# Front and first window of a gated delta-rule kernel: chunk loads among ScalarE's copies, projection pair by pair, the second chunk turned early, and the first systems solved on VectorE

## The chip, the cores and the metric

The kernel runs on one core of a Trainium2 chip. Its engines are TensorE (PE; its weight loads are PEld), VectorE (DVE), ScalarE (ACT), GpSimd (POOL) and SyncE (SP, which here only issues DMAs and waits). They run side by side and wait for one another by semaphores. The metric is the device time in microseconds of one execution, as the median of several runs.

## The reference

`x` is 8 sequences of 1024 tokens with 256 features, in float32. Layer normalization, an attention of the delta-rule kind with 16 heads of 16 features, a residual sum, and then a mixture of experts. Only the beginning of the first half matters for this change:

```python
x = x + attn(layernorm(x), ln_g, ln_b, w_qkvb, b_qkvb, w_out, b_out)
x = x + ffn(layernorm(x), ...)            # router, top 8 of 64 experts, shared expert

def attn(x, ...):                         # normalizes its input once more
    proj = normed @ w_qkvb + b_qkvb       # 256 -> 4 * 256
    q, k, v, beta = split(proj, 4); beta = sigmoid(beta)
    k = k / max(norm(k), 1e-6)            # per head
    def step(S, inp):                     # 1024 steps, S is 16x16 per sequence and head
        retrieval = S @ k_t
        S = S + outer(beta_t * (v_t - retrieval), k_t)
        return S, S @ q_t
    return x + scan(step) @ w_out + b_out
```

## The kernel before

The program is a series of blocks with a barrier between them: `front`, `scan`, `attn_out`, `route`, `experts`. In the scan the 128 partitions are the 8 x 16 pairs of sequence and head (the "lanes"); the 1024 steps are taken in 16 windows of 64 steps, and a window in 16 blocks of 4 steps. Before a window's blocks can run, its lanes (q, k, v, beta) must be in SBUF, its keys normalized, and for each block a small triangular system of 4 steps solved (`X`), which says how the four updates of a block depend on one another.

**`front`** (lines 123 to 273). Tokens are loaded in 8 chunks `xs[:, r]` of 128 steps by 8 sequences, 1 MB each. SP loads chunk 0 and the weights; ScalarE issues the loads of chunks 1 to 7 (line 187) and then takes two square roots (`roots`), which VectorE needs twice in its chain of small operations (`norms`). Both layer normalizations are folded into one scale `r12` and one `shift` per token. ScalarE then normalizes chunk 0 (`xh`), two sequences at a time; TensorE turns each pair (4 transposes into `tp`) and ScalarE copies it with gain and offset into `nT`, 2 copies a pair. When all four pairs have been turned, TensorE runs 16 groups of the projection (2 matmuls of 128x512 each, two records per matmul in the trace; `GROUPS`, four PSUM banks `pj`). VectorE adds the bias to each group (`stage`, line 240) and after each of the first 14 groups computes the statistics of 4 of the remaining 56 rows of tokens (line 208); then `norms` for these 56. SP stores a pair of groups whenever both halves are staged (lines 159 to 165): the lanes go to DRAM as steps 0 to 127, windows 0 and 1.

**`scan`, its beginning** (lines 276 to 958). SP loads window 0's lanes, then chunk 1 of x into `xw`, then window 1's lanes. ScalarE waits for the first, computes sigmoid (`beta`) and squares, the root of the keys' norms; VectorE sums the squares and scales the keys; GpSimd forms the products of key pairs (`pairs`: `gprod`, then `hprod`), TensorE adds them up (`sum_g`, `sum_h`), ScalarE copies the sum to `G`, and GpSimd solves the systems in 12 operations (`solve`). Meanwhile ScalarE normalizes `xw`, TensorE turns it half a chunk at a time, ScalarE copies, and TensorE begins to project window 2, since in each window the lanes of two windows later are projected beside the blocks. In a block VectorE goes `retrieve`, `reduce`, `apply_x` (waits for `x_ready` in a window's first block), `sum_x`, `expand` for two halves of the state; TensorE adds the update to the state in PSUM; ScalarE copies the state (`Sc`) and `u`; GpSimd multiplies the copied state with the queries (`sqp`) and `u` with `KQ` (`uq`). For windows 1 to 15 pairs and solve run on GpSimd inside the blocks of the window before.

The order of the work is written out by hand: each engine has its own list, and semaphore counts tie them together.

Of the kernel before, what the change touches and what calls it, by code (L numbers as in the profile page):

```python
# [7 lines left out]
ALU = mybir.AluOpType  # L8
# [55 lines left out]
def build(nc, x, ln_g, ln_b, w_qkvb, b_qkvb, w_out, b_out, router_w, w_gate, w_up, w_down, ws_gate_up,  # L64
# [6 lines left out]
    with ExitStack() as keep:  # L71
        def sb(name, shape, dt=F32):
# [11 lines left out]
                      for n in ("w_in", "v_in", "x_in", "added")}  # L84
# [26 lines left out]
def projection_buffers(nc, c):  # L111

    return {n: c.enter_context(nc.sbuf_tensor("pj_" + n, shape, F32)) for n, shape in (
        ("W", [P, KC, PROJ]), ("bias", [P, PROJ]), ("gain", [P, KC]), ("off", [P, KC]),
        ("nT", [P, 2, KC, B, P // 2]))}
# [7 lines left out]
def front(nc, m, w, x, ln_g, ln_b, w_qkvb, b_qkvb, lanes_dram):  # L123

    with ExitStack() as c:
# [3 lines left out]
        def sem(name):  # L129
# [4 lines left out]
        W, bias, gain, off, nT = (w[n] for n in ("W", "bias", "gain", "off", "nT"))  # L134
        xs, xh, stage, eps = sb("xs", [P, BT, B, D]), sb("xh", [P, B, D]), sb("stage", [P, B, PROJ]), sb("eps", [P, 1])
        tp = [c.enter_context(nc.psum_tensor(f"fr_tp{k}", [P, KC, 2, P], F32)) for k in range(2)]
        pj = [c.enter_context(nc.psum_tensor(f"fr_pj{k}", [P, GN], F32)) for k in range(NP)]
        (w_in, stat, chain, need_sqrt, have_sqrt, id0, xh_ready, tp_ready, nT_ready, pj_ready, staged) = map(sem, (
            "w_in", "stat", "chain", "need_sqrt", "have_sqrt", "id0", "xh_ready", "tp_ready", "nT_ready", "pj_ready",
            "staged"))  # L140
        x_in = [sem(f"x_in{k}") for k in range(3)]
        part, parts = (lambda r: (r + 3) // 4), (1, 4, 3)
# [3 lines left out]
        CHAIN = 14  # L146
# [29 lines left out]
        def _(act):  # L176
# [7 lines left out]
            act.wait_ge(x_in[0], 16)  # L184
            act.wait_ge(w_in, 64)
            for r in range(1, BT):
                act.dma_start(xs[:, r], chunk(r)).then_inc(x_in[part(r)], 16)
            roots(0, 0, B)
            act.wait_ge(chain, CHAIN)
            for b in range(B):  # L190
                act.activation(xh[:, b], xs[:, 0, b], ACT.Identity, bias=m["shift"][:, b:b + 1],
                               scale=m["r12"][:, b:b + 1]).then_inc(xh_ready, 1)
                if b % 2 == 1:
                    g = b // 2
                    act.wait_ge(tp_ready, g + 1)
                    for k in range(KC):
                        act.activation(nT[:, :, k, 2 * g:2 * g + 2, :].rearrange("p u b t -> p b u t"),
                                       tp[g % 2][:, k].rearrange("p b (u t) -> p b u t", u=2),
                                       ACT.Identity, bias=off[:, k:k + 1], scale=gain[:, k:k + 1]).then_inc(nT_ready, 1)
            roots(1, B, TILES)  # L200
# [1508 lines left out]
```

## Time and profile before

| | us |
|---|---|
| timed runs: median of 3 (lowest, highest) | 2292.44 (2290.63, 2294.47) |
| the profiled execution | 2304.29 |
| its span | 2302.2 |
| VectorE's first add in the projection starts | 43.72 |
| window 0's lanes: load issued | 80.10 |
| VectorE's first `apply_x` | 128.05 |

| engine | busy us | share of the span |
|---|---|---|
| TensorE matmul | 1827.9 | 79% |
| VectorE | 1687.5 | 73% |
| GpSimd | 1337.8 | 58% |
| ScalarE | 854.6 | 37% |

How to read the rows further down. A timeline row has start, length, engine, line, operation, output and inputs, and in brackets the idle time before and what ended it; where it stands for several instructions (x4), the length is that of the whole group. A `q` behind an engine's name means its queue of DMA issues. A row of busy times has the stretch and its length, then busy time with the count of instructions for TensorE, its weight loads, VectorE, ScalarE and GpSimd, the granted clock of TensorE (1.00 is full speed), the DMA engines' busy share, and GB/s. A row by form has the shapes, the count, total busy time and the mean in ns, and the idle time before. A row of one line has the shortest, median and longest duration in ns and the first and last start.

### The profile page before, as it was taken

The page shows a single profiled execution, that of the slowest core. Times are in us where ns is not written, and L with a number is a line of the kernel's source. Part 1 is how long each engine was busy: PE and PEld are TensorE (multiplying, and loading weights), DVE is VectorE, ACT ScalarE, POOL GpSimd, SP SyncE. Part 2 cuts the span into 40 slices and gives each one's busy share as a digit, 9 for nine tenths or more (in the row PEclk, how much of TensorE's full clock was granted, in tenths as well). Part 3 has the DMA queues.
Part 4 walks back from the last instruction along what each step waited for, and adds up shares of the span by engine and source line. Part 5 has one row for each costly group of instructions (what it writes and reads, how often), then busy time and mean ns, then how long its engine had stood idle before and what let it go on. Part 6 is the DMA issues. An engine that isn't in the chain of part 4 may idle for free. (4 is left out here: it accounts for less than half of the span.)

```text
span 2302.2 us, 39618 instructions
## 1 busy us (share of the span) xinstructions
PE 1827.9 (79%) x11264; PEld 1441.7 (63%) x11264; DVE 1687.5 (73%) x4120; ACT 854.6 (37%) x2355; POOL 1337.8 (58%) x1094
## 2 busy tenths in 40 slices
PE   3569989889889888888888897774689886677775
PEld 1357767767768677676677776663555554566664
DVE  3479998988989989989989999983544543545452
ACT  1234544544544544534444433225032321122221
POOL 0278778768678778777786787757000000455554
PEclk9789999999999999999999999997889998788888
DMA  6502122122120311311221211007352222577774
GB/s 198 139 19 74 38 74 74 38 66 64 48 75 23 89 57 38 92 57 38 83 58 35 74 28 46 10 1 226 99 145 78 77 75 72 129 171 176 171 177 80
DMA packets 281824, 190.69 MB, mean 83 GB/s; under 512 B 177712, under 2 KB 273072, under 8 KB 279600
## 3 DMA queue, kind: packets, MB, share of 16 engines
q1 hardware_dynamic: 262080, 162.33, 24.4%
q0 software_dynamic: 12288, 18.88, 4.8%
q10 hardware_dynamic: 7280, 7.34, 1.0%
q8 instruction: 85, 1.39, 0.2%
q14 instruction: 91, 0.75, 0.1%
HBM read 117.97 MB, written 70.55 MB: 82 GB/s over the span
## 5 line engine op out<-in xcount | busy, mean ns | idle before, releaser
L602 PE MATMUL sc_S<-sc_outer,ident 128*128 128x128 f32 x4096 | 590.0, 290 | 212.4 <-DVE sc_outer L928 174.2
L602 PEld LDWEIGHTS sc_S<-sc_outer,ident 128*128 128x128 f32 x4096 | 506.3, 195 | 361.2 <-issue 185.9
L827 POOL TENSOR_TENSOR sc_sqp<-sc_Sc,sc_lanes 128x1024 f32<-128x1024 f32 x256 | 518.2, 2024 | 141.6 <-ACT sc_Sc L513 138.0
L906 DVE TENSOR_REDUCE sc_DU<-sc_prod 128x32 f32<-128x544 f32 x512 | 370.8, 724 | 39.7 <-DVE sc_prod L894 37.2
L894 DVE TENSOR_TENSOR sc_prod<-sc_S,sc_lanes 128x512 f32<-128x512 f32 x512 | 351.2, 686 | 52.6 <-PE sc_S L602 31.0
L928 DVE TENSOR_TENSOR sc_outer<-sc_DU,sc_lanes 128x512 f32<-128x512 f32 x512 | 353.1, 690 | 17.1
L513 ACT COPY sc_Sc<-sc_S 128x128 f32<-128x128 f32 x512 | 191.6, 387 | 393.5 <-DVE sc_prod L894 393.1
L809 POOL TENSOR_TENSOR sc_uq<-sc_U,sc_KQ 128x256 f32<-128x256 f32 x256 | 196.9, 769 | 163.4 <-ACT sc_U L462 163.4
L609 PE MATMUL sc_OT<-ident,sc_sqp 128*128 128x128 f32 x2048 | 276.5, 280 | 0.0
L609 PEld LDWEIGHTS sc_OT<-ident,sc_sqp 128*128 128x128 f32 x2048 | 243.7, 146 | 0.0
L656 PE MATMUL sc_pj<-pj_W,pj_nT 128*128 128x512 f32 x448 | 237.5, 613 | 0.0
L462 ACT COPY sc_U<-sc_DU 128x64 f32<-128x64 f32 x256 | 54.5, 213 | 309.2 <-DVE sc_outer L928 309.1
L1504 POOL MEMSET ex_zero<- 128x1 f32 x1 | 0.1, 98 | 290.7 <-POOLq L57 290.7
L914 DVE TENSOR_TENSOR sc_xprod<-sc_X,sc_DU 128x128 f32<-128x128 f32 x512 | 141.9, 277 | 34.5 <-POOL sc_X L800 34.4
L923 DVE TENSOR_REDUCE sc_DU<-sc_xprod 128x32 f32<-128x128 f32 x512 | 148.3, 290 | 8.8
L1542 PE MATMUL ex_gu<-ex_xT,wgu 128*96 128x128 f32 x1024 | 148.9, 307 | 1.1 <-ACT ex_xT L1588 0.5
L1542 PEld LDWEIGHTS ex_gu<-ex_xT,wgu 128*96 128x96 f32 x1024 | 135.0, 187 | 6.9 <-issue 1.8
L1481 POOL DMA_INDIRECT out_dram<-ex_yw,ex_tok_cur x64 | 102.3, 1598 | 40.6 <-issue 40.6
L676 PEld LDWEIGHTS sc_GH<-sc_hprod,ident 128*128 128x128 f32 x512 | 77.3, 190 | 34.0 <-issue 34.0
L751 POOL TENSOR_TENSOR sc_hprod<-sc_lanes 128x1024 f32<-128x1024 f32 (+1 forms) x64 | 98.4, 1552 | 0.0
L1232 PE MATMUL rt_gu<-rt_shared_dn,rt_act_in 96*128 96x256 f32 x256 | 74.5, 455 | 21.5 <-DVE rt_act_in L1371 21.5
L1529 PE MATMUL ex_tp<-ident,ex_xg 128*128 128x128 f32 x128 | 29.7, 318 | 73.9 <-DMA ex_xg<-rows_dram,ex_tok_cur 73.8
(171 smaller groups left out, 2836.2 us busy)
## 6 DMA issues: line engine op xcount, KB each, us to landing
sc_lanes<-lanes_dram SPq DMA_DIRECT2D x16, 2048.0 KB, 8.0
lanes_dram<-sc_stage SPq DMA_DIRECT2D x112, 256.0 KB, 4.1
wgu<-in_L_ffn_w_gate_dram SPq DMA_DIRECT2D x64, 192.0 KB, 3.0
wgu<-in_L_ffn_w_up_dram SPq DMA_DIRECT2D x64, 192.0 KB, 3.5
wd<-in_L_ffn_w_down_dram SPq DMA_DIRECT2D x64, 192.0 KB, 3.7
rows_dram<-rt_rows SPq DMA_DIRECT2D x16, 640.0 KB, 3.4
scan_dram<-sc_ow SPq DMA_DIRECT2D x16, 512.0 KB, 4.3
x_again<-in_L_attn_x_dram SPq DMA_DIRECT2D x8, 1024.0 KB, 12.0
```

Source lines behind the costliest of these rows:

```text
L513: act.copy(Sc[:, i % RS, :, h * HI:(h + 1) * HI].rearrange("p j i -> p i j"), S[h][:, 0:HI * HD].rearrange("p (i j) -> p i j", j=HD)).then ...
L602: last = pe.matmul(S[h][:, 0:HI * HD].rearrange("p (i j) -> p i j", j=HD), m["ident"][:], outer[:, h, :, t, :], start=False, stop=t == MB ...
L609: return pe.matmul(OT[:, 0:P], piece.rearrange("p r t -> p (r t)"), m["ident"][:], start=start, stop=stop, is_transpose=True)
L656: last = pe.matmul(pj[:], nT[:, u, k, 2 * g:2 * g + 2, :].rearrange("p b t -> p (b t)"), by_head(W[:, k], half), start=False, stop=k == 1, ...
L809: pool.tensor_tensor(uq[:, g, :, r].rearrange("p s (t i) -> p s t i", i=HD), U[:, b % R].rearrange("p i (s o) -> p s o i", o=1) .broadcast ...
L827: pool.tensor_tensor(sqp[:, g, :, r].rearrange("p j (t i) -> p j t i", i=HD), Sc[:, b % RS].rearrange("p j (o i) -> p j o i", o=1) .broadc ...
L894: v.tensor_tensor(prod[:, b % 2, half[h], :, 0:HD], S[h][:, 0:HI * HD].rearrange("p (i o j) -> p i o j", o=1, j=HD) .broadcast_to([P, HI, ...
L906: v.tensor_reduce(diff[b % 2][:, h], prod[:, b % 2, half[h]], AX.X, ALU.add, negate=True).then_inc(step[h], 1)
L914: v.tensor_tensor(xprod[:, h], X[:, s, b, half[h], :].rearrange("p i (a b) -> p i a b", b=MB), diff[b % 2][:, h].rearrange("p i (o b) -> p ...
L923: v.tensor_reduce(Up[b % 2][:, half[h], :], xprod[:, h], AX.X, ALU.add).then_inc(u_ready, 1)
L928: v.tensor_tensor(outer[:, h], Up[b % 2][:, half[h], :].rearrange("p i (t o) -> p i t o", o=1) .broadcast_to([P, HI, MB, HD]), key, ALU.mu ...
L1542: last = pe.matmul(gu[d][0:FH, g * 2 + f, :], WGU[:, r, g, k, f * FH:(f + 1) * FH], xT[:, d, k, :], start=k == 0, stop=k == KC - 1)
```

## The change

ScalarE loads the square-root table on a small dummy operation at the start (`warm`). The normalization of chunk 0 moves from ScalarE to VectorE. ScalarE issues the load of chunk g + 1 behind the copies of pair g, and the loads of chunks 5 to 7 behind that of chunk 4. TensorE projects a pair as soon as it is turned, with the next pair's turn ahead of it. The statistics of chunk 1 get their own `norms` as soon as they are there; ScalarE then normalizes chunk 1 into `xw`, which is now a buffer of both blocks, TensorE turns its first half-chunk within `front`, around the last pair's projection, and ScalarE copies it over the half of `nT` that has been used. The remaining 48 rows have a third `norms`. In the scan the load, normalization and turns of chunk 1 are gone. ScalarE takes the squares ahead of the sigmoid. The 12 operations of window 0's solve run on VectorE, between its second `retrieve` and its first `apply_x`; the later windows' solves stay on GpSimd.

The diff, cut to its core:

```diff
@@ front, ScalarE
-            act.wait_ge(x_in[0], 16)
+            act.wait_ge(chain, 1)
+            act.activation(warm[:], eps[:], ACT.Sqrt)
+            roots(0, 0, B)
             act.wait_ge(w_in, 64)
-            for r in range(1, BT):
-                act.dma_start(xs[:, r], chunk(r)).then_inc(x_in[part(r)], 16)
-            roots(0, 0, B)
-            act.wait_ge(chain, CHAIN)
-            for b in range(B):
-                act.activation(xh[:, b], xs[:, 0, b], ACT.Identity, bias=m["shift"][:, b:b + 1],
-                               scale=m["r12"][:, b:b + 1]).then_inc(xh_ready, 1)
...
-            roots(1, B, TILES)
+            for g in range(PAIRS_OF_B):
+                copy_nT(g, 2)
+                load_chunk(g + 1)
+            for r in range(PAIRS_OF_B + 1, BT):
+                load_chunk(r)
+            roots(1, B, 2 * B)
+            act.wait_ge(chain, SECOND)
+            for b in range(B):
+                act.activation(xw[:, b], xs[:, 1, b], ACT.Identity, bias=m["shift"][:, B + b:B + b + 1],
+                               scale=m["r12"][:, B + b:B + b + 1]).then_inc(xw_ready, 1)
+            act.wait_ge(pj_ready, B)
+            for g in range(PAIRS_OF_B):
+                copy_nT(PAIRS_OF_B + g, 1)
+            roots(2, 2 * B, TILES)
@@ front, VectorE
+                    v.wait_ge(chain, CHAIN)
+                    for b in range(B):
+                        v.tensor_scalar(xh[:, b], xs[:, 0, b], r12[:, b:b + 1], shift[:, b:b + 1], ALU.mult, ALU.add
+                                        ).then_inc(xh_ready, 1)
...
+                        if i == 2 * B:
+                            v.wait_ge(stat, 2 * B)
+                            norms(B, 2 * B, 1)
             v.wait_ge(stat, TILES)
-            norms(B, TILES, 1)
+            norms(2 * B, TILES, 2)
@@ front, TensorE
+            turn(xh, xh_ready, 0, 0)
+            for g in range(PAIRS_OF_B):
+                if g + 1 < PAIRS_OF_B:
+                    turn(xh, xh_ready, g + 1, g + 1)
+                project(g)
+            for g in range(PAIRS_OF_B, B - 1):
+                project(g)
+            for g in range(2):
+                turn(xw, xw_ready, g, PAIRS_OF_B + g)
+            project(B - 1)
+            for g in range(2, PAIRS_OF_B):
+                turn(xw, xw_ready, g, PAIRS_OF_B + g)
@@ scan, SP
             load(0, 0)
-            load_x(1)
@@ scan, ScalarE
-            act.wait_ge(consts, 2)
-            begin(0, 0, 0)
-            norms(0)
-            put_v(0, 0)
-            for j in range(B):
-                normalize_x(1, j)
             act.wait_ge(pj_ready, 2)
             set_bias(0)
-            for g in range(PAIRS_OF_B):
-                copy_nT(0, 0, g)
+            act.wait_ge(consts, 2)
+            act.wait_ge(loaded[0], 17)
+            act.activation(sq[:], kind(0, k_), ACT.Square).then_inc(sq_ready, 1)
+            norms(0)
+            act.activation(beta[:, 0].rearrange("p n i a -> p n a i"), steps(0, b_, 0, MB), ACT.Sigmoid
+                           ).then_inc(beta_ready, 1)
+            put_v(0, 0)
+            act.wait_ge(beta_ready, 2)
             copy_g(0, 0)
@@ scan, TensorE
-            for g in range(PAIRS_OF_B):
-                turn_x_waits(0, g, 1)
-                turn_x(0, g)
+            pe.nop().then_inc(tp_ready, PAIRS_OF_B)
@@ scan, GpSimd
-            for k in range(3 * MB):
-                solve(0, 0, k)
@@ scan, VectorE
+            def first_solve():
...
+                v.wait_ge(G_ready, 3)
+                v.wait_ge(beta_ready, 2)
+                v.tensor_tensor(by, late(1), g(1), ALU.mult).then_inc(solved, 1)
+                v.tensor_tensor(N2[:], late(2), g(2), ALU.mult).then_inc(solved, 1)
+                v.tensor_tensor(N3[:], late(3), g(3), ALU.mult).then_inc(solved, 1)
...
+                for lag in range(1, MB):
+                    v.tensor_tensor(lag_of(X[:, 0], lag), lag_of(X[:, 0], lag), early(lag), ALU.mult
+                                    ).then_inc(x_ready if lag == MB - 1 else solved, 1)
...
                     retrieve(1)
+                    if first and b == 0:
+                        first_solve()
                     apply_x(0, at + 3)
```

The first place is ScalarE's list at the start of `front`; rows are of one kind of instruction each, x4 is a run of four. Before (`fr_xs` are the chunks, `fr_xh` the normalized one):

```order
L187 DMA fr_xs<-in_L_attn_x_dram 128x8x256 [waits fr_w_in,fr_x_in0]
L187 DMA fr_xs<-in_L_attn_x_dram 128x8x256 x6
L180 ACT_TABLE_LOAD
L180 ACTIVATE r<-var,fr_eps 128x8 [waits fr_need_sqrt]
L182 ACTIVATE r<-tmp,fr_eps 128x8 [waits fr_need_sqrt]
L191 ACTIVATE fr_xh<-fr_xs,shift,r 128x256 [waits fr_chain]
```

And now:

```order
L201 ACT_TABLE_LOAD
L201 ACTIVATE fr_warm<-fr_eps 128x1 [waits fr_chain]
L183 ACTIVATE r<-var,fr_eps 128x8 [waits fr_need_sqrt]
L185 ACTIVATE r<-tmp,fr_eps 128x8 [waits fr_need_sqrt]
L196 ACTIVATE pj_nT<-fr_tp,pj_off,pj_gain 128x2x2x64 [waits fr_tp_ready,fr_w_in]
L196 ACTIVATE pj_nT<-fr_tp,pj_off,pj_gain 128x2x2x64
L189 DMA fr_xs<-in_L_attn_x_dram 128x8x256
...
L196 ACTIVATE pj_nT<-fr_tp,pj_off,pj_gain 128x2x2x64 [waits fr_tp_ready]
L196 ACTIVATE pj_nT<-fr_tp,pj_off,pj_gain 128x2x2x64
L189 DMA fr_xs<-in_L_attn_x_dram 128x8x256 x4
L183 ACTIVATE r<-var,fr_eps 128x8 [waits fr_need_sqrt]
```

The roots stand ahead of all loads; the loads stand behind the copies of each pair, the last four in a row, and behind these four stands the root of chunk 1.

The second place is TensorE's list through `front`, before and now (`fr_tp` are turns, `fr_pj` is the projection):

```order
L261 MATMUL fr_tp<-ident,fr_xh 128x128 x16
L270 MATMUL fr_pj<-pj_W,pj_nT 128x512 x32
```

```order
L286 MATMUL fr_tp<-ident,fr_xh 128x128 x8
L298 MATMUL fr_pj<-pj_W,pj_nT 128x512 x4
L286 MATMUL fr_tp<-ident,fr_xh 128x128 x4
L298 MATMUL fr_pj<-pj_W,pj_nT 128x512 x4
L286 MATMUL fr_tp<-ident,fr_xh 128x128 x4
L298 MATMUL fr_pj<-pj_W,pj_nT 128x512 x20
L286 MATMUL fr_tp<-ident,pj_xw 128x128 x8
L298 MATMUL fr_pj<-pj_W,pj_nT 128x512 x4
L286 MATMUL fr_tp<-ident,pj_xw 128x128 x8
```

Two pairs are turned ahead of the first projection, and chunk 1's turns surround the last.

The third place is VectorE's list in the scan's first block, now (`sc_prod` is `retrieve`, `sc_DU` the sums, `sc_X` the systems, `sc_xprod` `apply_x`):

```order
L966 TENSOR_TENSOR sc_prod<-sc_S,sc_lanes 128x32x16 [waits sc_S_ready]
L931 TENSOR_TENSOR sc_X<-sc_beta,sc_G 128x256x3 [waits sc_beta_ready,sc_G_ready]
L932 TENSOR_TENSOR sc_N<-sc_beta,sc_G 128x512
L933 TENSOR_TENSOR sc_N<-sc_beta,sc_G 128x256
L935 TENSOR_TENSOR sc_T<-sc_X 128x512 [waits sc_solved]
L937 TENSOR_TENSOR sc_X<-sc_N,sc_T 128x256x2 [waits sc_solved]
L938 TENSOR_TENSOR sc_T<-sc_N,sc_X 128x256
...
L947 TENSOR_TENSOR sc_X<-sc_X,sc_beta 128x256x3 [waits sc_solved]
L947 TENSOR_TENSOR sc_X<-sc_X,sc_beta 128x256x2
L947 TENSOR_TENSOR sc_X<-sc_X,sc_beta 128x256
L986 TENSOR_TENSOR sc_xprod<-sc_X,sc_DU 128x128 [waits sc_x_ready,sc_step0]
```

Between the first and the last of these rows there was nothing before; the 12 operations stood in GpSimd's list behind its products.

## Rows read from the trace of the kernel before

**Rows 1.** Busy time of each engine in two stretches (columns: see above).

```profile
40.00:77.00 37.00, 29.46 (x65) 12.67 (x64) 31.70 (x87) 1.70 (x4) 0.00 (x0) 0.97 0.65 114
112.00:128.00 16.00, 4.28 (x32) 4.03 (x30) 0.00 (x0) 1.72 (x8) 15.14 (x13) 0.71 0.00 0
```

**Rows 2.** Timeline, ScalarE and VectorE, front: start, length, engine, line, operation, idle before.

```profile
10.37 14.54 ACTq L187 DMA_DIRECT2D fr_xs<-in_L_attn_x_dram  x7
28.23 1.09 ACT L191 ACTIVATE fr_xh<-fr_xs,shift,r 128x256 f32<-128x256 f32 x2 [0.67 <-DVE shift L224]
30.59 1.02 ACT L197 ACTIVATE pj_nT<-fr_tp,pj_off,pj_gain 128x256 f32<-128x256 f32 x2 [1.27 <-PE fr_tp L261]
...
26.56 0.20 DVE L216 RECIPROCAL r<-r 128x8 f32<-128x8 f32 x1 [16.30 <-ACT r L180]
28.43 0.17 DVE L228 TENSOR_SCALAR rs<-r 128x8 f32<-128x8 f32 x1
```

**Rows 3.** The seven chunk loads of line 187, and the fifth in the timeline.

```profile
L187 ACTq DMA_DIRECT2D fr_xs<-in_L_attn_x_dram x7: 443/2820/2937, 10.4 to 22.0; - x7
DMA to landing us min/median/max: 5.5/11.7/11.9
...
16.04 2.94 ACTq L187 DMA_DIRECT2D fr_xs<-in_L_attn_x_dram  x1
```

**Rows 4.** TensorE and VectorE in the projection: timeline, and one microsecond of it.

```profile
39.05 1.12 PE L261 MATMUL fr_tp<-ident,fr_xh 128*128 128x128 f32 x4 [2.09 <-ACT fr_xh L191]
39.96 10.62 PE L270 MATMUL fr_pj<-pj_W,pj_nT 128*128 128x512 f32 x20
...
47.54 0.67 DVE L240 TENSOR_TENSOR fr_stage<-fr_pj,pj_bias 128x512 f32<-128x512 f32 x1
70.38 1.27 DVE L240 TENSOR_TENSOR fr_stage<-fr_pj,pj_bias 128x512 f32<-128x512 f32 x2
...
47.00:48.00 1.00, 1.00 (x4) 0.52 (x3) 1.00 (x3) 0.00 (x0) 0.00 (x0) 1.00 0.24 39
```

**Rows 5.** Timeline of SP's queue: the scan's first load.

```profile
80.10 0.35 SPq L384 DMA_DIRECT2D sc_lanes<-lanes_dram  x1
```

**Rows 6.** Timeline up to the first solved system, and one microsecond of TensorE's sum.

```profile
87.93 1.28 ACT L448 ACT_TABLE_LOAD   x1 [12.68 <-DMA sc_lanes<-lanes_dram]
91.04 1.05 ACT L450 ACTIVATE sc_sq<-sc_lanes 128x1024 f32<-128x1024 f32 x1
...
95.88 3.72 POOL L751 TENSOR_TENSOR sc_gprod<-sc_lanes 128x768 f32<-128x768 f32 x3 [15.13 <-issue]
99.56 6.00 POOL L751 TENSOR_TENSOR sc_hprod<-sc_lanes 128x1024 f32<-128x1024 f32 x4
111.62 1.74 POOL L770 TENSOR_TENSOR sc_X<-sc_beta,sc_G 128x768 f32<-128x768 f32 x1 [6.07 <-ACT sc_G L498]
...
106.61 4.65 PE L667 MATMUL sc_GH<-sc_gprod,ident 128*128 128x96 f32 x32
107.00:108.00 1.00, 1.00 (x6) 1.00 (x6) 0.00 (x0) 0.00 (x0) 0.00 (x0) 0.50 0.00 0
...
128.05 0.29 DVE L914 TENSOR_TENSOR sc_xprod<-sc_X,sc_DU 128x128 f32<-128x128 f32 x1 [30.23 <-POOL sc_X L800]
```

**Rows 7.** Durations by form on VectorE and GpSimd; one scaling beside a product.

```profile
L868 DVE TENSOR_TENSOR sc_lanes<-sc_lanes,sc_inv 128x1024 f32<-128x1024 f32 x16 | 19.5, 1216 | 0.0
L1358 DVE TENSOR_TENSOR rt_ex<-rt_ex,rt_mask 128x256 f32<-128x256 f32 x16 | 6.8, 426 | 0.5
L827 POOL TENSOR_TENSOR sc_sqp<-sc_Sc,sc_lanes 128x1024 f32<-128x1024 f32 x256 | 518.2, 2024 | 141.6 <-ACT sc_Sc L513 138.0
...
L862 DVE TENSOR_SCALAR sc_inv<-sc_inv x16: 181/773/787, 93.7 to 1403.8; 128x64 f32<-128x64 f32 x16
...
149.86 0.78 POOL L809 TENSOR_TENSOR sc_uq<-sc_U,sc_KQ 128x256 f32<-128x256 f32 x1 [1.61 <-ACT sc_U L462]
149.91 0.78 DVE L862 TENSOR_SCALAR sc_inv<-sc_inv 128x64 f32<-128x64 f32 x1
```

More of the change, by code:

```diff
@@ L200, in _, with load_chunk, copy_nT @@
-            roots(1, B, TILES)
+            def load_chunk(r):
+                act.dma_start(xs[:, r], chunk(r)).then_inc(x_in[part(r)], 16)
+            def copy_nT(at, halves):
+                act.wait_ge(tp_ready, at + 1)
+                g = at % PAIRS_OF_B
+                for k in range(KC):
+                    act.activation(nT[:, 0:halves, k, 2 * g:2 * g + 2, :].rearrange("p u b t -> p b u t"),
+                                   tp[g % 2][:, k, :, 0:halves * HT].rearrange("p b (u t) -> p b u t", u=halves),
+                                   ACT.Identity, bias=off[:, k:k + 1], scale=gain[:, k:k + 1]).then_inc(nT_ready, 1)
@@ L248, in _, with turn @@
                         i += 1
+                        if i == 2 * B:
+                            v.wait_ge(stat, 2 * B)
+                            norms(B, 2 * B, 1)
             v.wait_ge(stat, TILES)
-            norms(B, TILES, 1)
+            norms(2 * B, TILES, 2)
         @block.tensor
         def _(pe):
-            pe.wait_ge(id0, 2)
-            for g in range(B // 2):
-                pe.wait_ge(xh_ready, 2 * g + 2)
-                if g >= 2:
-                    pe.wait_ge(nT_ready, 2 * (g - 1))
+            def turn(source, ready, g, at):
+                pe.wait_ge(ready, 2 * g + 2)
+                if at >= 2:
+                    pe.wait_ge(nT_ready, 2 * (at - 1))
@@ L259, in _, with project @@
                 for b in range(2):
                     for k in range(KC):
-                        last = pe.transpose(tp[g % 2][:, k, b], xh[:, 2 * g + b, k * P:(k + 1) * P], m["ident"][:])
+                        last = pe.transpose(tp[g % 2][:, k, b], source[:, 2 * g + b, k * P:(k + 1) * P], m["ident"][:])
                 last.then_inc(tp_ready, 1)
-            pe.wait_ge(w_in, 64)
-            for q in range(GROUPS):
-                g, half = q // 2, q % 2
-                pe.wait_ge(nT_ready, 2 * (g % 4 + 1))
-                if q >= NP:
-                    pe.wait_ge(staged, q - NP + 1)
-                for j in range(KC):
-                    last = pe.matmul(pj[q % NP][:], nT[:, g // 4, j, 2 * (g % 4):2 * (g % 4) + 2, :]
-                                     .rearrange("p b t -> p (b t)"),
-                                     by_head(W[:, j], half), start=j == 0, stop=j == KC - 1)
-                last.then_inc(pj_ready, 1)
+            def project(g):
+                u, pair = g // PAIRS_OF_B, g % PAIRS_OF_B
+                pe.wait_ge(nT_ready, 2 * (pair + 1))
+                for half in range(2):
+                    q = 2 * g + half
+                    if q >= NP:
+                        pe.wait_ge(staged, q - NP + 1)
+                    for j in range(KC):
+                        last = pe.matmul(pj[q % NP][:], nT[:, u, j, 2 * pair:2 * pair + 2, :]
+                                         .rearrange("p b t -> p (b t)"),
+                                         by_head(W[:, j], half), start=j == 0, stop=j == KC - 1)
+                    last.then_inc(pj_ready, 1)
@@ L289, in sem @@
             return sems[-1]
-        W, bias, gain, off, nT = (w[n] for n in ("W", "bias", "gain", "off", "nT"))
+        W, bias, gain, off, nT, xw = (w[n] for n in ("W", "bias", "gain", "off", "nT", "xw"))
         HT = P // 2
@@ L951, in _ @@
                 normalize(0, 0, k)
-            window(0, 0)
+            window(0, 0, first=True)
             window(1, 1)
```

58 lines of the change are left out of this document (39 added, 19 removed).

## The prediction, made blind

> **What bounds the kernel now.** I read the engines' busy time by stretch first, then the timeline up to 166 us, then the waits, the chunk loads, and durations by form. The change ends at the first solved block, so only the first 128 us matter, and the question is which wait ends last there. The reader is to see two long idle spells of VectorE. The first: its chain of small operations was ready for a square root at about 10.3 us, and the reciprocal behind that root starts at 26.56 after 16.30 us idle, because ScalarE first issued seven chunk loads (14.54 us) and then loaded a table [rows 2]. After that VectorE sets the pace of the projection: 31.70 of 37 us busy [rows 1]; from the add at 47.54 to the one at 70.38 there are 12 steps of 1.90 us, each one add and four statistics, while TensorE is done earlier [rows 4]. The second: VectorE waits 30.23 us, until 128.05, for the system solved on GpSimd [rows 6], which runs 15.14 of the last 16 us [rows 1]. Behind 128 us the blocks follow one another by data, so what is won before moves the end by the same amount.
>
> **Part 1, the front.** ScalarE's table load now runs ahead of the data and its loads are gone from ahead of the roots. The reciprocal moves from 26.56 to about 10.26 + 0.4 = 10.7, and what waits for the shift from 28.23 to 12.3. Eight normalizations move to VectorE. No row has that form. A 128x256 product of two inputs costs VectorE 0.43 [rows 7], two such normalizations cost ScalarE 1.09 [rows 2]; I take 0.4 each, with 0.2 (the shortest scaling, [rows 7]) and 0.55 as bounds. Only the first pair is waited for, so either end moves under 0.4 us. Pair 0 is ready at 13.1, turned in 1.1 [rows 4] and copied in 1.02 [rows 2]: projection starts at 15.3 instead of 39.96. The order was four turns, then 16 groups; now pair 1 is turned ahead of pair 0's projection, which lies beside pair 0's copy and costs nothing.
>
> TensorE's pace: 20 of the 128x512 records took 10.62 us from 39.96, while from 47 to 48 four ended in 1 us at granted clock 1.00 (0.43 each) [rows 4]. 20 x 0.43 = 8.5, so about 4.9 records went at half pace, until 44.1, 5.0 us after its uninterrupted work began at 39.05. I carry that over: slow until 13.1 + 5.0 = 18.1. Pair 0 (8 records): 3.3 slow, 4.7 quick, ends 20.1. Turn of pair 2: 0.6, 20.7. Pair 1: 8 x 0.43, 24.1. Turn of pair 3: 24.7. Its copy ends at 25.8.
>
> Now the new wait. Behind that copy ScalarE issues chunks 4 to 7, and only then takes the roots of chunk 1, for which VectorE stands still. Queued behind VectorE's wait are all later adds, and behind them TensorE (four banks) and SP's stores. Seven issues took 14.54 us, the shortest 0.44 and the median 2.82; the first load landed 5.5 us after its issue, at 15.9, and the fifth issue could start at 16.04 [rows 2, 3]. I read this as: a fourth load in flight is only taken when the first has landed. Chunk 3 (issued at 21.7) is still in flight at 25.8, so the last of four issues ends when chunk 4 has landed, 5.5 us on: 31.3. Bounds: four at 0.44, 1.8 us; four at 2.94, 11.8 us. From the root, 0.3 ahead of the reciprocal at 26.56, to the end of the last small operation at 28.6 is 2.4 us [rows 2], so the third add starts at 33.7; before, the same add started at 47.54. Gain 13.8, with bounds 17.5 and 7.5.
>
> Hidden: from there VectorE has the same 12 steps of 1.90 and the same tail, as chunks 5 to 7 are wanted only at the ninth add (45 us) and land by 31.3 + 11.7 = 43. ScalarE's eight normalizations of chunk 1 (4.3 us) and its copies lie beside VectorE's adds. TensorE gets 16 more transposes (2.2 us ahead of the last pair); it needs 1.71 us for a group that VectorE takes 1.90 to empty, and has several groups' lead by the banks. If that cover went, at most these 2.2 us would show. SP's tail (last stores and barriers, from the last add's end at 71.65 [rows 4] to the next block's load at 80.10 [rows 5]) hangs on the last add and moves with it, to 66.3.
>
> **Part 2, first load to first solved system.** I count from the landing, 87.9 [rows 6], as L. GpSimd's pair products began at L+8.0. Square now stands ahead of the sigmoid, which takes table load and sigmoid (87.93 to 91.04, 3.1 us) off: L+4.9. ScalarE's late table load and sigmoid (again some 3.1 us), and a copy of 1024 elements that I take to be no dearer, begin once the norms' root is out, about L+2.8, and end by L+9; the products hide them. TensorE's turns of x and first projection, which held the sum over products from 99.6 to 106.61, are done ahead. The sum starts at L+4.9+3.7+0.1 = L+8.7. It took 4.65 us, part of it at clock 0.50, where six records ended per us [rows 6]; starting from rest, all 32 go at that pace: 5.3 us, and the copy of G ends at L+14.4 (the solve's start was 111.62, L+23.7). Bounds for the sum: 4.65 and 9.3.
>
> The solve is 12 operations: two of 768, four of 512, six of 256 elements. No row has them on VectorE. 1024 elements with both inputs in SBUF cost 1.216, 256 cost 0.426 [rows 7], which is 1.03 ns an element: 0.96, 0.69, 0.43. Sum 7.2, with nine hand-overs of 0.035: 7.5 us. GpSimd took 111.62 to 128.05, 16.4. Bounds: 7.0 (some overlap) and 16.4 (VectorE no quicker over these strides). I take 7.5, nearest to the rows of the same engine.
>
> Contention comes in here. The scaling of 64 elements on VectorE takes 181 to 787 ns; the one at 149.91 took 0.78 us, and beside it stands a GpSimd product that ran from 149.86 to 150.64 [rows 7]. So one engine can be held until the other is through. In the new order GpSimd finishes hprod at L+4.9+3.7+6.0 = L+14.6 and then takes the first state product sqp (2024 ns, [rows 7]) at about L+15, when ScalarE has copied the state: both in the middle of the solve. Held for both, VectorE loses 0.3 + 2.0 = 2.3; bounds 0 and 3. I take 2.3. The Trainium skill, in "SBUF — State Buffer", section "Who interferes with whom", states that a VectorE instruction with two SBUF inputs and a GpSimd instruction that reads SBUF exclude each other for their whole length. That is the form of all 12 solve operations, and by that rule the 2.3 stand; if it were only true of the scaling's form, the time would be 2.3 less. No row here shows a two-input product of VectorE beside GpSimd.
>
> First apply: L+14.4+7.5+2.3 = L+24.2 instead of 128.05 - 87.93 = L+40.1, gain 15.9. The first load no longer shares the queues with a load of x; between 0 and 0.8 us, I take 0.2. The second sums end by L+24 even at half pace, ahead of the first update (L+26), so they cost nothing. Behind it the block is as before.
>
> **Sum.** 13.8 + 15.9 + 0.2 = 29.9. The profiled execution took 2304.29 (span 2302.2), so it would take 2274.4. The median of the timed runs, 2292.44, is 11.85 under the profiled one; I take the same difference off it: 2262.5.
>
> **Rivals.**
>
> (a) No holding during the solve. For: no row of this form beside GpSimd. Against: the scaling's 0.78. 2260.2.
>
> (b) Issues behind single copies cost the short 0.44. For: the first ones did. Against: five of seven were near 2.9, the pace at which 1 MB moves. ScalarE is free 3.7 us sooner: 2258.8. The Trainium skill, "DMA: Bandwidth & Descriptors", section "Issuing engines are not separate DMA queues", calls the time to initiate a DMA usually small relative to the DMA itself; that would make this the outcome, while the rows here put most issues at the transfer's own length.
>
> (c) The solve's strided access makes VectorE as slow as GpSimd: +8.9, 2271.4. Against: the scaled keys' product, a broadcast over strides too, has the plain price of the form (1216 ns for 1024).
>
> (d) TensorE stays at half pace in the front, as the waits between its pieces have grown. Then a group takes 3.4 instead of 1.90 us: 12 x 1.5 = 18, plus 6 before the restart: the front loses 10 instead of gaining 14, total gain 6: about 2286. Against: VectorE's stop leaves it only one long gap, and it recovered within 5 us before.
>
> (e) Slower. The scan's loop now starts at another phase and is granted the low clock more often. Price: a block's update of the state has 16 records; at clock 0.50 six ended per us [rows 6], 2.7 us, at twice the clock 1.3, so up to 1.3 us more for a block. It decides from 23 more slow blocks of 256 (29.9/1.3). For: in the sum over products the clock was still low, and VectorE waits for each update. Against: nothing in the loop's order changes.
>
> That the change doesn't do what it says: the order of instructions shows it does, except that the loads issued "between" the copies are three; four stand in a row ahead of the roots.
>
> **How the numbers follow.** Forecast 0.48, (a) 0.17, (b) 0.12, (c) 0.08, (d) 0.06, (e) 0.03, no gain left by mishaps unnamed 0.02, other gains 0.04. (a) and (b) together give 2256.5. The range goes from 2255.5 to 2271: it holds the forecast, (a), (b) and nearly (c). 0.2% (4.6 us) is about what a measurement can tell from no change. Faster 0.95, same 0.02, slower 0.03.
>
> **What would show it.** First projection record at 15 to 16 us; ScalarE's four issues in a row, 5 to 6 us; VectorE idle until about 32 and the third add at 33 to 35; next block's load near 66; product pairs 5 us behind the landing; the solve 7.5 us plus a wait of 2 us in which one operation of 0.4 to 1 us reads as over 2; first apply 24 us behind the landing. Wrong if the third add comes after 38, or the solve takes over 12 us, or if the blocks behind 128 us take longer than before.

## The result and the profile after

| | before | changed |
|---|---|---|
| timed together, us: median (lowest, highest), 5 runs each | 2294.47 (2290.63, 2301.27) | 2274.35 (2273.31, 2279.49) |
| ratio of the two, 95% interval | | 0.9902 [0.9881, 0.9923] |
| the profiled execution | 2304.29 | 2274.35 |
| VectorE's third add in the projection starts | 47.54 | 35.07 |
| window 0's load issued | 80.10 | 67.51 |
| VectorE's first `apply_x` | 128.05 | 102.78 |
| `attn_out` starts | 1560.4 | 1535.5 |

The kernel is about 1% faster; a repetition further down gives 0.9893. The median lies 11.85 us above the forecast and 3.35 us above the range.

First the front. These are timeline rows of the changed kernel: ScalarE and its DMA queue, then VectorE, then TensorE.

```profile
10.44 0.30 ACT L183 ACTIVATE r<-var,fr_eps 128x8 f32<-128x8 f32 x1 [8.12 <-DVEq L231]
25.00 1.83 ACTq L189 DMA_DIRECT2D fr_xs<-in_L_attn_x_dram  x2
26.86 5.76 ACTq L189 DMA_DIRECT2D fr_xs<-in_L_attn_x_dram  x2
32.67 0.30 ACT L183 ACTIVATE r<-var,fr_eps 128x8 f32<-128x8 f32 x1 [6.66 <-issue]
...
12.52 2.67 DVE L247 TENSOR_SCALAR fr_xh<-fr_xs,r,shift 128x256 f32<-128x256 f32 x8
19.06 0.69 DVE L262 TENSOR_TENSOR fr_stage<-fr_pj,pj_bias 128x512 f32<-128x512 f32 x1 [3.59 <-PE fr_pj L298]
33.00 0.20 DVE L233 RECIPROCAL r<-r 128x8 f32<-128x8 f32 x1 [8.31 <-ACT r L183]
35.07 0.69 DVE L262 TENSOR_TENSOR fr_stage<-fr_pj,pj_bias 128x512 f32<-128x512 f32 x1
57.92 1.27 DVE L262 TENSOR_TENSOR fr_stage<-fr_pj,pj_bias 128x512 f32<-128x512 f32 x2
...
15.66 4.98 PE L298 MATMUL fr_pj<-pj_W,pj_nT 128*128 128x512 f32 x8 [0.32 <-ACT pj_nT L196]
```

ScalarE's first root is at 10.44, not 26.2, and TensorE's projection begins at 15.66 instead of 39.96 [rows 4]. Then comes the new stall: behind the last copy the issues of chunks 4 to 7 run until 32.6, the root of chunk 1 follows at 32.67, and VectorE's reciprocal had waited 8.31 us for it. From the third add at 35.07 on, the steps have the old length: 12 of them bring VectorE to 57.92, 1.90 us each.

Then the way to the first solved system: SP's loads, ScalarE's squares, GpSimd, TensorE's sum, VectorE.

```profile
67.51 8.08 SPq L427 DMA_DIRECT2D sc_lanes<-lanes_dram  x2
...
75.31 1.06 ACT L617 ACTIVATE sc_sq<-sc_lanes 128x1024 f32<-128x1024 f32 x1 [3.54 <-DMA sc_lanes<-lanes_dram]
...
80.13 3.75 POOL L793 TENSOR_TENSOR sc_gprod<-sc_lanes 128x768 f32<-128x768 f32 x3 [11.96 <-issue]
91.46 2.77 POOL L869 TENSOR_TENSOR sc_sqp<-sc_Sc,sc_lanes 128x1024 f32<-128x1024 f32 x1 [1.63 <-ACT sc_Sc L555]
...
83.94 6.66 PE L711 MATMUL sc_GH<-sc_gprod,ident 128*128 128x96 f32 x32 [8.33 <-POOL sc_gprod L793]
...
90.92 1.54 DVE L931 TENSOR_TENSOR sc_X<-sc_beta,sc_G 128x768 f32<-128x768 f32 x1 [8.09 <-ACT sc_G L540]
92.32 2.46 DVE L932 TENSOR_TENSOR sc_N<-sc_beta,sc_G 128x512 f32<-128x512 f32 x1
95.35 1.09 DVE L935 TENSOR_TENSOR sc_T<-sc_X 128x512 f32<-128x512 f32 x1
97.95 0.43 DVE L940 TENSOR_TENSOR sc_N<-sc_N,sc_T 128x256 f32<-128x256 f32 x1
99.66 3.02 DVE L947 TENSOR_TENSOR sc_X<-sc_X,sc_beta 128x768 f32<-128x768 f32 x3
102.78 0.29 DVE L986 TENSOR_TENSOR sc_xprod<-sc_X,sc_DU 128x128 f32<-128x128 f32 x1
```

The products start 4.8 us behind the landing, with which the squares start (8.0 before, [rows 6]); the sum over them takes 6.66 us, not 4.65. In the solve, look at two kinds of rows. Line 932 (512 elements) reads 2.46 us, and GpSimd's product beside it 2.77 where it takes 2.02 elsewhere [rows 7]. And line 935, also 512 elements with nothing beside it, reads 1.09 where my interpolation had 0.69.

### The profile page after: what moved, and what is told of

It is laid out like the page before. It is cut to its first block and busy times, and to the rows that moved or that the text cites. A ratio compares the mean times of both kernels' runs of the same rounds, so it can differ in the third digit from the quotient of the medians.

```text
span 2272.6 us, 39635 instructions
## 1 busy us (share of the span) xinstructions
PE 1823.1 (80%) x11264; PEld 1439.0 (63%) x11264; DVE 1700.3 (75%) x4155; ACT 850.1 (37%) x2348; POOL 1323.7 (58%) x1082
## 5 line engine op out<-in xcount | busy, mean ns | idle before, releaser
L653 PE MATMUL sc_OT<-ident,sc_sqp 128*128 128x128 f32 x2048 | 271.7, 277 | 0.0
L653 PEld LDWEIGHTS sc_OT<-ident,sc_sqp 128*128 128x128 f32 x2048 | 238.8, 144 | 0.0
L1092 PE MATMUL ao_ps<-ao_w_out_sb,ao_oT 128*128 128x256 f32 x256 | 63.6, 410 | 33.1 <-DMA ao_oT<-scan_dram 32.4
```

The source lines that it names most:

```text
L653: return pe.matmul(OT[:, 0:P], piece.rearrange("p r t -> p (r t)"), m["ident"][:], start=start, stop=stop, is_transpose=True)
```

## The experiments

All runs were compared with the kernel before on the same chip. As executions differ by several microseconds, I read each mechanism from marks of the trace and use the timed ratios only for the whole. Five of the changes below (the state product held back, the packed tiles, both versions with zeros, the loads ahead of everything) were executed only once, under the profiler, and have no ratio.

### The two kernels once more

No edit. The changed kernel:

> The changed kernel, unaltered, to see how far its executions differ. Theory A: the change moves everything behind the first solved block by 25 us (first apply 128.05 to 102.78, the block attn_out 1560.4 to 1535.5 in the two traces); what else lay between the two profiled executions (4.5 us in route, 1.9 in experts) is spread from one execution to the next, and my subtraction of 11.85 us from the profiled time was the error. Then attn_out starts again at 1535 +- 1, the blocks behind it take some 730 to 750 us and differ between executions by up to 6 us, and the ratio comes out near 0.989. Rival B: some 5 us are given back behind the scan whatever the execution: ratio 0.991 or above, with blocks behind the scan longer than 742 us on average in the changed kernel than in the one before.

The kernel before:

> The kernel before, unaltered, profiled and timed once more. Theory A: first apply again at 128.0, attn_out again near 1560.4; route and experts together differ from the first trace (291.3 and 353.3 us) by some us, down to 5 or 10 less, as the profiled 2304.3 lay 10 above the timed runs. Rival B: route and experts are again 644.6 us within 1 us, and the profiled time again near 2304.

The timed ratio of the changed kernel was 0.9893 [0.9871, 0.9915]; that of the kernel before against itself 0.9989 [0.9971, 1.0008]. The 17 timed executions of the kernel before ranged from 2292.80 to 2313.37 us, with a median of 2301.95. Marks of the trace and the lengths of the later blocks, read from four traces, in us (a length goes from a block's start to the next one's; the expectations count `route` from the end of `attn_out` to its own last instruction, which is some 1.5 us less):

| | before, first | before, again | changed, first | changed, again |
|---|---|---|---|---|
| VectorE's third add starts | 47.54 | 47.61 | 35.07 | 33.67 |
| VectorE's first `apply_x` | 128.05 | 128.38 | 102.78 | 101.47 |
| `attn_out` starts | 1560.4 | 1560.4 | 1535.5 | 1534.4 |
| `attn_out` takes | 95.9 | 95.7 | 97.3 | 97.0 |
| `route` takes | 292.6 | 289.4 | 288.5 | 292.2 |
| `experts` takes | 353.3 | 349.9 | 351.4 | 349.0 |
| profiled execution | 2304.29 | 2297.44 | 2274.35 | 2274.26 |

Theory A held. The kernel before repeats its marks up to the end of the scan within 0.4 us, the changed one within 1.4 us, and the change is worth 25 to 27 us there. So a mark of a single run can be 1.4 us off. The start of `attn_out` is the weaker of the two last marks: over all thirteen traces it comes 1430.0 to 1433.0 us behind the first apply. Behind the scan `route` and `experts` differ by 2 to 4 us each between executions of one and the same kernel.

`attn_out` is 1.1 to 1.6 us longer in the changed kernel, and TensorE's granted clock goes with it. TensorE stands idle in the block and then starts again; these are the busy times from 32 to 40 us behind the block's start, for the kernel before, the changed kernel, and the last run below (36 zeros together with the other changes):

```profile
1592.40:1600.40 8.00, 6.70 (x24) 5.69 (x25) 3.09 (x9) 8.00 (x18) 8.00 (x13) 0.73 0.20 66
1567.48:1575.48 8.00, 6.58 (x17) 5.35 (x18) 1.94 (x5) 8.00 (x17) 8.00 (x12) 0.55 0.20 74
1554.66:1562.66 8.00, 6.93 (x26) 5.91 (x27) 3.44 (x9) 8.00 (x17) 8.00 (x13) 0.75 0.21 61
```

In the three traces with a mean clock of 0.72 to 0.75 there the block takes 95.6 to 95.9 us, in the other ten, with 0.54 to 0.56, 97.0 to 97.7. What decides which of the two it gets is not shown.

The profiled execution of the kernel before was not above the timed ones by a fixed amount: the second was 2297.44, below the median of 2301.95.

### Chunk 1's root ahead of the last loads

```diff
-            for r in range(PAIRS_OF_B + 1, BT):
-                load_chunk(r)
             roots(1, B, 2 * B)
+            for r in range(PAIRS_OF_B + 1, BT):
+                load_chunk(r)
...
-        part, parts = (lambda r: min(r, (r + 4) // 3)), (1, 1, 3, 3)
+        part, parts = (lambda r: r), (1,) * BT
```

> Chunk 1's root stands ahead of the loads of chunks 5 to 7 on ScalarE, and each chunk has its own semaphore. Theory: the 8.3 us that VectorE idled in the front were ScalarE's blocked issues (1.83 and 5.76 us). Then the root starts at about 26.4 instead of 32.67, VectorE's third add at about 28.8 instead of 35.07, and everything behind moves 5 to 6.3 us, less what chunk 2 to 4 come late (chunk 4 lands near 30, and is wanted at about 36). Rival: the adds then wait for the data or TensorE instead, gain under 2 us.

ScalarE and its queue, then VectorE:

```profile
26.38 0.29 ACT L183 ACTIVATE r<-var,fr_eps 128x8 f32<-128x8 f32 x1
27.41 5.22 ACTq L189 DMA_DIRECT2D fr_xs<-in_L_attn_x_dram  x3
...
26.71 0.20 DVE L233 RECIPROCAL r<-r 128x8 f32<-128x8 f32 x1 [1.87 <-ACT r L183]
28.78 0.69 DVE L262 TENSOR_TENSOR fr_stage<-fr_pj,pj_bias 128x512 f32<-128x512 f32 x1
```

The root came at 26.38, the three loads were issued from 27.41 on, where the second root starts, and the third add started at 28.78, 6.3 us sooner than in the first trace of the changed kernel and 4.9 sooner than in the second. `attn_out` started at 1529.8, 4.6 to 5.7 us sooner than in the two traces of the changed kernel; the ratio was 0.985 [0.9825, 0.9876]. So 6.4 of the 8.31 us that VectorE had waited were ScalarE's blocked issues; the 1.87 us that are left are a wait for the last pair's copies, which still stand ahead of the root. Neither data nor TensorE was close behind, but here each chunk has its own semaphore, and in the changed kernel chunks 2 to 4 share one.

### The chunk loads ahead of everything

```diff
-            roots(0, 0, B)
+            act.wait_ge(x_in[0], 16)
             act.wait_ge(w_in, 64)
+            for r in range(1, BT):
+                load_chunk(r)
+            roots(0, 0, B)
             for g in range(PAIRS_OF_B):
                 copy_nT(g, 2)
-                load_chunk(g + 1)
-            for r in range(PAIRS_OF_B + 1, BT):
-                load_chunk(r)
```

> The seven chunk loads stand ahead of ScalarE's first root again, as before the change; the early table load and all else stay. Theory: the issues block ScalarE from 10.4 to 24.9, so the first root comes at 24.95 instead of 10.44 and VectorE's first add at 33.6 instead of 19.06; but chunk 1's root then waits for nothing (8.3 us less), so the third add comes at 41.1 instead of 35.07: of the front's gain of 12.5 us 6 are the loads', and the rest is the pairwise projection, the early table and VectorE's normalization. Rival: with the data early and the issues gone from behind, it all comes out within 2 us of the changed kernel.

```profile
10.51 14.49 ACTq L189 DMA_DIRECT2D fr_xs<-in_L_attn_x_dram  x7
...
33.12 0.69 DVE L262 TENSOR_TENSOR fr_stage<-fr_pj,pj_bias 128x512 f32<-128x512 f32 x1 [3.03 <-PE fr_pj L298]
42.36 0.69 DVE L262 TENSOR_TENSOR fr_stage<-fr_pj,pj_bias 128x512 f32<-128x512 f32 x1
```

The first add came 14.1 us later than in the changed kernel, the third 7.3 us later (42.36), a little more than forecast; against the changed kernel's second trace it was 8.7. Against 47.54 before the change, the front keeps 5.2 of its 12.5 us without the move of the loads; 7.3 are the move's. `attn_out` started at 1542.1.

### The first solve back on GpSimd

```diff
             for k in range(2 * MB - 1):
                 pairs(0, 0, k)
+            for k in range(3 * MB):
+                solve(0, 0, k)
             window(0, 0)
...
-            window(0, 0, first=True)
+            window(0, 0)
```

> The 12 operations of the first solve are back on GpSimd behind its products, all else as changed. By the trace the solve and its wait took 11.86 us on VectorE (90.92 to 102.78) and 16.43 on GpSimd before. Theory: first apply at 91.0 + 16.4 = 107.4, 4.6 us later than in the changed kernel. By the blind sum (7.5 plus 2.3) it would be 6.6. Rival: with VectorE's half of the gain gone nothing changes, since TensorE's second sum or a load is late next: under 1 us.

GpSimd's first solve operation and VectorE's first apply:

```profile
90.97 1.74 POOL L812 TENSOR_TENSOR sc_X<-sc_beta,sc_G 128x768 f32<-128x768 f32 x1 [0.25 <-ACT sc_G L540]
...
107.41 0.29 DVE L988 TENSOR_TENSOR sc_xprod<-sc_X,sc_DU 128x128 f32<-128x128 f32 x1 [23.68 <-POOL sc_X L842]
```

The apply came at 107.41, 16.44 us behind the start of the solve; in the changed kernel it was 11.86. Moving the solve is thus worth 4.6 us (16.44 - 11.86), not the 6.6 of my sum. `attn_out` started at 1538.0, 2.5 to 3.6 us later; where the rest of the 4.6 went is not shown, but this is within the 3 us by which the distance between the two marks varies. The ratio, 0.9896 [0.9873, 0.9920], can't tell this from the changed kernel's.

### GpSimd's first state product held back

```diff
             for k in range(2 * MB - 1):
                 pairs(0, 0, k)
+            pool.wait_ge(x_ready, MB + 1)
             window(0, 0)
```

> GpSimd's first state product is held until VectorE's first solve is done, all else as changed. In the changed kernel the solve's second operation (512 elements, line 932) read 2.46 us while that product ran from 91.46 to 94.23, itself 2.77 instead of 2.02. Theory (the two engines exclude each other): the second operation falls to 0.7 to 0.9 us, the product to 2.02, and the first apply comes 1.6 to 1.8 us sooner after the solve's start (11.86 us, to about 10.1). Rival: the 2.46 is the price of this operation's broadcast and strides; then it stays and only the product moves.

VectorE, then GpSimd:

```profile
90.50 1.55 DVE L932 TENSOR_TENSOR sc_X<-sc_beta,sc_G 128x768 f32<-128x768 f32 x1 [7.37 <-ACT sc_G L540]
91.89 0.68 DVE L933 TENSOR_TENSOR sc_N<-sc_beta,sc_G 128x512 f32<-128x512 f32 x1
93.13 1.11 DVE L936 TENSOR_TENSOR sc_T<-sc_X 128x512 f32<-128x512 f32 x1
100.59 0.29 DVE L987 TENSOR_TENSOR sc_xprod<-sc_X,sc_DU 128x128 f32<-128x128 f32 x1
...
100.57 2.02 POOL L869 TENSOR_TENSOR sc_sqp<-sc_Sc,sc_lanes 128x1024 f32<-128x1024 f32 x1 [10.43 <-DVE sc_X L948]
```

With nothing beside it the 512-element operation took 0.68 us instead of 2.46, and the product, now behind the solve, 2.02 instead of 2.77. The solve and its waits took 10.09 us (90.50 to 100.59), 1.77 less. The two engines had excluded each other. That is the rule of the Trainium skill, "SBUF — State Buffer", section "Who interferes with whom", on a VectorE instruction with two SBUF inputs beside a GpSimd instruction that reads SBUF; this run agrees, with 2.46 against 0.68 us.

### The solve in packed tiles

```diff
-                v.tensor_tensor(by, late(1), g(1), ALU.mult).then_inc(solved, 1)
+                v.tensor_tensor(N1[:], late(1), g(1), ALU.mult).then_inc(solved, 1)
...
-                v.tensor_tensor(T2[:], by[..., 1:3], by[..., 0:2], ALU.mult).then_inc(solved, 1)
+                v.tensor_tensor(T2[:], N1[..., 1:3], N1[..., 0:2], ALU.mult).then_inc(solved, 1)
...
+                for lag, whole in ((1, N1), (2, T2), (3, N3)):
+                    v.tensor_tensor(lag_of(X[:, 0], lag), whole[:], early(lag), ALU.mult
```

> The first solve works in packed tiles and writes its results to X, whose rows are strided, only in the last three operations; same counts of operations and elements. In the changed kernel the operations that touch X cost 1.0 to 1.1 us for 512 elements and 0.56 to 0.59 for 256, the one between packed tiles 0.43. Theory (strides cost, 2.5 us of the solve's excess over my sum): 512 falls to 0.7, 256 to 0.43, the solve by about 2 us, to 9.8. Rival: the price is that of the operation whatever the layout; no change over 0.3 us.

```profile
90.73 0.96 DVE L931 TENSOR_TENSOR sc_N<-sc_beta,sc_G 128x768 f32<-128x768 f32 x1 [8.46 <-ACT sc_G L541]
94.68 0.69 DVE L935 TENSOR_TENSOR sc_T<-sc_N 128x512 f32<-128x512 f32 x1
98.00 1.50 DVE L947 TENSOR_TENSOR sc_X<-sc_N,sc_beta 128x768 f32<-128x768 f32 x1
99.34 1.03 DVE L947 TENSOR_TENSOR sc_X<-sc_T,sc_beta 128x512 f32<-128x512 f32 x1
100.92 0.29 DVE L986 TENSOR_TENSOR sc_xprod<-sc_X,sc_DU 128x128 f32<-128x128 f32 x1
```

The first operation (768 elements) fell from 1.54 to 0.96, the 512-element one of line 935 from 1.09 to 0.69: exactly my interpolation. Those that still write X kept 1.50 for 768 and 1.03 for 512. The solve took 10.19 us, 1.67 less. So 1.7 us of its excess over the sum were the layout of X, whose elements of one lag stand 20 bytes apart (five floats). The last three operations still write X, and what they cost above the packed price (1.0 us, by my interpolation) was not tested. The same page of the Trainium skill, "SBUF — State Buffer", states in its section "Specifications (TRN2)" that each access that crosses to a new 16-byte line pays a penalty; rows that fit are these two, 1.09 against 0.69.

### TensorE kept busy ahead of the sum

```diff
             for k in range(AHEAD):
                 project(0, 0, k)
+            for k in range(20):
+                pe.matmul(GH[:, 0:P], m["ident"][:], zero[:], start=True, stop=True)
             sum_g(0, 0, HD)
```

> Twenty matmuls of zeros by the identity stand between TensorE's first projection and its sum over products, in a bank that the sum overwrites; all else as changed. The sum took 6.66 us at granted clock 0.50 in the changed kernel. Theory: with TensorE kept busy the clock stands at 1.00 when the products are ready, the sum takes 2.7 to 3.5 us, and G comes 3 to 3.9 us sooner; as GpSimd still runs its products for q until 89.8, the solve's first operations are held by them, and the first apply gains only 1.5 to 3.5 us. Rival: the clock does not rise on such work, or the added matmuls end behind the products (they would have to take over 8.3 us), and the apply is as before or later.

TensorE's zeros and its sum, and the microsecond before the sum (the third figure from the end is the granted clock):

```profile
76.50 5.12 PE L760 MATMUL sc_GH<-sc_zero,ident 128*128 128x128 f32 x40
85.17 6.66 PE L711 MATMUL sc_GH<-sc_gprod,ident 128*128 128x96 f32 x32 [3.55 <-POOL sc_gprod L795]
...
84.00:85.00 1.00, 0.00 (x0) 0.00 (x0) 0.09 (x1) 0.65 (x1) 1.00 (x2) 0.67 0.00 0
```

No gain: the work ended at 81.62, 3.55 us ahead of the products, the clock had begun to fall (0.67 from 84 to 85 us), and the sum took 6.66 us at 0.50 again. The theory's condition, TensorE busy until the products are there, was not met. So a longer one:

```diff
-            for k in range(20):
+            for k in range(36):
```

> 36 instead of 20 matmuls of zeros ahead of the sum. With 20 they ended 3.55 us before the products were ready, the granted clock stood at 1.00 until 83 us and at 0.67 between 84 and 85, and the sum took 6.66 us at 0.50 as before. Theory: with the work reaching to within 0.5 us of the products (20 matmuls took 5.12 us, 16 more some 3.2) the sum runs at clock 1.00, in 2.7 to 3.5 us; G comes 3.2 to 3.9 us sooner, GpSimd still has 2.6 us of its products for q to run, which hold VectorE's first two solve operations, and the first apply gains 1 to 3 us counted from the products' start (22.65 us in the changed kernel, 80.13 to 102.78). Rival: no gain, as the wait for GpSimd eats all of it.

TensorE, GpSimd's products for q and its first state product, VectorE, and one microsecond of the sum:

```profile
76.32 8.99 PE L760 MATMUL sc_GH<-sc_zero,ident 128*128 128x128 f32 x72
85.36 3.81 PE L711 MATMUL sc_GH<-sc_gprod,ident 128*128 128x96 f32 x32
...
85.25 7.12 POOL L795 TENSOR_TENSOR sc_hprod<-sc_lanes 128x1024 f32<-128x1024 f32 x4
92.32 2.47 POOL L871 TENSOR_TENSOR sc_sqp<-sc_Sc,sc_lanes 128x1024 f32<-128x1024 f32 x1
...
89.49 2.40 DVE L933 TENSOR_TENSOR sc_X<-sc_beta,sc_G 128x768 f32<-128x768 f32 x1 [5.20 <-ACT sc_G L540]
91.74 1.17 DVE L934 TENSOR_TENSOR sc_N<-sc_beta,sc_G 128x512 f32<-128x512 f32 x1
92.83 2.35 DVE L935 TENSOR_TENSOR sc_N<-sc_beta,sc_G 128x256 f32<-128x256 f32 x1
102.67 0.29 DVE L988 TENSOR_TENSOR sc_xprod<-sc_X,sc_DU 128x128 f32<-128x128 f32 x1
...
86.00:87.00 1.00, 1.00 (x12) 1.00 (x10) 0.00 (x0) 0.00 (x0) 1.00 (x1) 1.00 0.06 16
```

At clock 1.00 the sum took 3.81 us, 2.85 less. From the products' start to the first apply it was 21.15 us (81.52 to 102.67) against 22.65, a gain of 1.5 only. In absolute time this trace shows none (102.67 against 102.78 and 101.47), as its products started later, at 81.52. Where the rest of the 2.85 went stands in the rows: VectorE's first three operations read 2.40, 1.17 and 2.35 us (1.55, 0.68 and 0.60 with GpSimd idle), the first two beside the products for q, which took 7.12 instead of 5.99, the third beside the state product, which took 2.47 instead of 2.02. A speedup of the sum moves the solve into GpSimd's products, and the two hold each other.

### Together

> Together: chunk 1's root ahead of the last three loads (6.0 us in its own run), the state product held, the packed solve, TensorE kept busy. Theory: 6.0 + 1.7 + 2.0 + 1.5 to 3.5 = 11 to 13 us less than the changed kernel to the first apply (102.8 to about 90.5), and the same to the end: ratio near 0.984. Rival: the parts hide one another (the product for q ends the solve's wait, or the load of the lanes does): 8 us or less.

The first apply came at 94.23, 8.6 us sooner than in the changed kernel, less than the 11 to 13 expected: 5.4 from the front (products at 74.70 instead of 80.13), 3.5 from the solve (8.37 instead of 11.86 us), and -0.4 from a sum that took 7.03 us, as the zeros gave nothing here either. The ratio was 0.984 [0.9813, 0.9866].

> The four changes together with 36 matmuls. From the start of the products to the first apply the one with 20 took 19.53 us (74.70 to 94.23). Theory: 1 to 3 us less, ratio near 0.983 (0.984 before, the difference within the measurement). Rival: no difference.

GpSimd's first product and VectorE's first apply:

```profile
74.06 3.77 POOL L796 TENSOR_TENSOR sc_gprod<-sc_lanes 128x768 f32<-128x768 f32 x3 [12.04 <-issue]
...
91.92 0.29 DVE L989 TENSOR_TENSOR sc_xprod<-sc_X,sc_DU 128x128 f32<-128x128 f32 x1
```

17.86 us instead of 19.53 between the two, 1.7 less, as expected. The ratio was 0.9838 [0.9824, 0.9851], the best of all runs: 1.6% less than the kernel before, where the change alone gives 1.1%. The last step can't be told from the one before it by timing.

## Why the prediction was wrong

The direction was right and so were the waits that it named; the time was not in the range. Two steps failed, the base and the size of the gain, and an accident hid the second. Either alone would have left the time inside the range, which ends at 2271: with the base right and the gain of 29.9 it would have been 2269.7, with the gain right and the old base 2267.1.

**The step from the profiled time to the median.** "I take the same difference off it" was the larger error. Taking 11.85 us off the profiled execution puts the forecast on the median of three timed runs, 2292.44 - 29.9 = 2262.5, and gives that base no bounds. But it was a low draw: the two runs of the kernel before that were added beside the changed one took 2301.27 and 2298.81, the median of 17 later ones was 2301.95 (up to 2313.37), and the second profiled execution took 2297.44. From 2274.35 and the measured 25.3 us to the first apply the base comes out at 2299.6, 7.2 us above the one used; together with the 4.6 us below this is the error of 11.85 us. That the error equals the difference taken off is chance. `route` and `experts` alone bring 2 to 4 us each from one execution to another, while the range was made of the rivals of the change and held nothing for this.

**The sum of the terms was too large.** It said 29.9; the first apply moved from 128.05 to 102.78, 25.3, which is 4.6 less, and in the second pair of traces from 128.38 to 101.47, 26.9, which is 3.0 less. Term by term:

- Front, 13.8 forecast: 12.5 measured (third add at 35.07, forecast 33.7), and 13.9 in the second pair of traces (47.61 to 33.67). So this term held within what executions differ by. The first projection record came at 15.66 for 15.3, pair 3's copy ended at 26.0 for 25.8: these steps held. By the queue's rows two of the four issues took 1.83 us from 25.00 and the other two 5.76; from the copy's end they held ScalarE for 6.6 us instead of 5.5. My reading, that a fourth load in flight is only taken when the first has landed, gave a last issue that ends at 31.3; it ended at 32.6. Rival (b) fell: issues behind single copies did take 0.37 to 0.44 us, but the four in a row did not. The run with the root ahead of three of them shows that the stall was worth 4.9 to 6.3 us.
- The load alone on the queues, 0.2 forecast: 0. SP's load was issued at 67.51, and the squares began at 75.31, 7.8 us later, as before.
- Products 4.9 us behind the landing: 4.8.
- The sum over products, 5.3 forecast: 6.66 (5.78 to 7.04 over the seven traces of changed kernels without added zeros). I had read "six ended per us" from a window's count; a window counts every record that overlaps it. 32 records in 6.66 us are 4.8 per us.
- The solve, 7.5 forecast: about 10.1 without contention. Rival (c), strides, was half right: they cost 1.7 us here in the operations that the packed form frees, and the last three, which it does not free, still read 1.5, 1.03 and 0.59 for an interpolated 0.96, 0.69 and 0.43. This is the term that missed by most.
- The holding, 2.3 forecast: 1.77. It fell on the state product alone. With the sum late, GpSimd's products had ended at 89.83, before the solve began at 90.92. Rival (a), no holding, fell with the run that held the product back.

**An accident.** The forecast for the profiled execution was 2274.4, and it took 2274.35. That looks like a hit and is none: of the 29.9 us some 25 came from the change, 6.0 from `route` and `experts`, which were quicker in that one execution, and `attn_out` gave 1.4 back.

Rivals (d) and (e) fell: TensorE's groups never held VectorE up after the third add, and the windows behind the first have the same length in both kernels (87 to 92 us, window by window within 0.7 us). What (e) feared for the scan, another phase and the low clock, may be what `attn_out` shows, at 1.1 to 1.6 us. What was claimed of the hidden parts, ScalarE's late sigmoid, chunk 1's turns and SP's tail, held: the tail from the last add's end to the next load was 8.3 us (59.19 to 67.51), 8.45 before.

## What to carry to other kernels

An engine that issues large DMAs in a row can be blocked for most of their transfer (14.5 us for seven of 1 MB, 7.6 for four): put whatever others wait for ahead of them, and look for the next wait behind the one that is moved. Work that goes from GpSimd to VectorE is only as cheap as its layout, and GpSimd's own products beside it can hold it up (2.46 against 0.68 us). And before a few microseconds are forecast on two thousand, take the base from several executions, and compare marks inside the trace ahead of the part that varies.

## What the hardware showed that I had not expected

- The first loads issued from ScalarE took 0.37 to 0.44 us each when they stood alone. Of the four in a row the first two took 1.83 us and the last two 5.76; three behind a root took 5.22.
- A two-input product on VectorE costs 0.69 us for 512 packed elements and 1.03 to 1.11 where at least one operand's elements lie 20 bytes apart; for 768 it is 0.96 and 1.50 to 1.57.
- TensorE at rest for 3.55 us behind 5.1 us of work was back at clock 0.50 for the next 6.66 us; with no rest it stayed at 1.00. What it saved there (2.85 us) came to 1.5 at the next wait.
